# Four moves in the engine queues of a fused graph layer

### What is the reference?

```
h      = relu(bn2(conv17(relu(bn1(conv1(x))))) + x)      # convolution over the nodes, 17 taps
s      = x @ w_se.T + b_se                               # 3 columns
A      = exp(-|s_n - s_m|^2) * adj
x_nmp  = A @ relu(x @ w_msg.T + b_msg)
gi, gh = [h, x_nmp] @ w_ih.T + b_ih, x @ w_hh.T + b_hh
r, z   = sigmoid(gi_r + gh_r), sigmoid(gi_z + gh_z)
nn     = tanh(gi_n + r * gh_n)
out    = layernorm(x + (1 - z) * nn + z * x)
```

### What was edited?

Four places in the queues are exchanged; no instruction is added or taken out.

- TensorE, last chunk of a gate stage: the four transposes of chunk 2 (`turn`) stand ahead of the last part of z, not behind it.
- ScalarE, setup: the first copy of the shared bank stands ahead of the high half of the third tap sum.
- VectorE, mix stage: the second operand rows (`rows(g, 1)`) stand behind the late low halves and no longer at the front.
- VectorE, mix stage: the low part of the first sums (`sums_lo(g, 0)`) stands ahead of the last `base` and of the shifts, not behind the first two shifts.

```diff
@@ gates, TensorE
                 if k == 0 and not last:
                     conv1(g + 1, k)
+                if k == NC - 1 and not last:
+                    turn(g, k - 1, last)
                 part(z_bank, ICZ, ck, stop=True).then_inc(z_done, 1)
@@ gru_stage, TensorE
                         gates(g, k, last)
-                        if k >= 1:
+                        if k in (1, 2):
                             turn(g, k - 1, last)
@@ setup, ScalarE
             d_hi(0, 3)
+            shared(0, 0, 0, True)
             act.wait_ge(tapsum_ready, 3)
             sum_hi(2)
-            shared(0, 0, 0, True)
@@ mix_stage, VectorE
-                if not first:
-                    rows(g, 1)
                 if first:
                     rows(g, 0, first)
...
                 late_lo(g, 2)
                 mask(g, 0)
                 late_lo(g, 3)
+                rows(g, 1)
                 residual(prev, NC - 1)
...
                 norm_mean(2)
                 norm_mean(3)
+                sums_lo(g, 0)
                 base(g, 3, first)
                 norm_shift(prev, 0)
                 norm_shift(prev, 1)
-                sums_lo(g, 0)
                 norm_shift(prev, 2)
```

### What does the profiler show before the change?

One profiled execution on the slowest core, in us unless ns is written; L12 is line 12 of the kernel. 1 busy time (PEld: TensorE's weight loads), 2 busy tenths in 40 slices (PEclk: granted clock), 3 DMA queues, 4 the chain that ended last, 5 costly groups with the idle time before them and its releaser, 6 DMA issues.

```text
span 292.8 us, 5034 instructions
## 1 busy us (share of the span) xinstructions
PE 284.1 (97%) x1500; PEld 236.7 (81%) x1500; DVE 246.6 (84%) x690; ACT 202.9 (69%) x464; POOL 45.8 (16%) x79
## 2 busy tenths in 40 slices
PE   8999999999999999999999999999999999999991
PEld 5787788788887878988888888988888798888881
DVE  2799899979999989659999997749999997935795
ACT  2988656598884769478874869568885767725454
POOL 3000004201102070002201252001100334000113
PEclk9999999999999999999999999999999999999998
DMA  7602441451113122732213041542201041340003
GB/s 240 236 0 75 144 160 57 118 215 48 53 37 110 72 73 108 196 129 72 72 36 107 2 142 72 184 175 72 72 30 41 0 143 72 85 130 0 13 25 107
DMA packets 12256, 27.23 MB, mean 93 GB/s; under 512 B 1362, under 2 KB 2132, under 8 KB 12116
## 3 DMA queue, kind: packets, MB, share of 16 engines
q1 hardware_dynamic: 11956, 26.03, 26.7%
q10 hardware_dynamic: 288, 1.05, 1.1%
HBM read 22.88 MB, written 4.19 MB: 92 GB/s over the span
## 4 chain that ended last, share of the span: by engine, by line
PE 63%; DVE 25%; issue 5%; ACT 4%; DMA 1%; POOL 1%; DVEq 0%; SPq 0%; POOLq 0%
PE bank L389 61%; DMA x<-xt_dram 1%; DVE EF L1299 1%; DVE c_lo L1394 1%; DVE EF L1313 1%; PE bank L659 1%; PE bank L442 1%; DVE ec_lo L1269 1%; DVE H L1382 1%; DVE V_lo L1318 1%; ACT hn L998 1%; DVE cw_lo L1219 1%; DVE first L1409 1%; ACT H L762 1%; DVE x_lo L1248 1%
## 5 line engine op out<-in xcount | busy, mean ns | idle before, releaser
L389 PE MATMUL bank<-x_hi,w_hl 128*128 128x512 f32 (+1 forms) x122 | 44.5, 405 | 0.0
L389 PE MATMUL bank<-c_hi,w_hl 128*128 128x512 f32 (+1 forms) x98 | 35.6, 390 | 0.0
L389 PE MATMUL bank<-m_hi,w_hl 128*128 128x512 f32 (+1 forms) x74 | 27.6, 392 | 0.0
L1135 POOL TENSOR_TENSOR EF<-EF 128x132 f32<-128x132 f32 x12 | 6.5, 542 | 134.1 <-DVE EF L1308 134.1
L389 PEld LDWEIGHTS bank<-x_hi,w_hl 128*128 128x128 f32 x122 | 22.9, 188 | 5.0 <-DVE x_lo L1248 0.5
L873 ACT ACTIVATE xn<-xn,first 128x128 f32<-128x128 f32 x48 | 19.1, 484 | 7.7 <-DVE first L1429 7.7
L389 PE MATMUL bank<-T_hi,cw_hi 128*128 128x256 f32 (+1 forms) x71 | 23.7, 334 | 0.0
L389 PE MATMUL bank<-x_lo,w_hl 128*128 128x512 f32 (+1 forms) x61 | 23.7, 388 | 0.0
L389 PE MATMUL bank<-ec_hi,cw_hi 128*128 128x512 f32 x56 | 22.9, 409 | 0.1
L389 PEld LDWEIGHTS bank<-c_hi,w_hl 128*128 128x128 f32 x98 | 18.4, 188 | 4.5 <-DVE m_lo L1376 0.5
L389 PE MATMUL bank<-ec_hi,cw_lo 128*128 128x512 f32 x56 | 22.0, 393 | 0.0
(11 more groups left out here) (183 smaller groups left out, 832.1 us busy)
## 6 DMA issues: line engine op xcount, KB each, us to landing
adj<-adj_dram SPq DMA_DIRECT2D x16, 512.0 KB, 5.0
x<-xt_dram SPq DMA_DIRECT2D x16, 256.0 KB, 3.3
xn<-xn_dram SPq DMA_DIRECT2D x16, 256.0 KB, 4.9
out_dram<-xn SPq DMA_DIRECT2D x15, 256.0 KB, 2.1
xr<-xt_dram SPq DMA_DIRECT2D x12, 256.0 KB, 3.7
xn<-wcv_dram SPq DMA_DIRECT2D x1, 1024.0 KB, 7.6
xr<-xt_dram ACTq DMA_DIRECT2D x1, 768.0 KB, 6.3
EF<-wsm_dram SPq DMA_DIRECT2D x1, 512.0 KB, 3.2
```

The source lines that it names most:

```text
L389: return nc.tensor.matmul(out, lhs, rhs, start=start, stop=stop, skip_group_check=True)
L1135: nc.gpsimd.tensor_tensor(next_diff(k), even[:, :, 2:], odd[:, :, 0:HQ - 2], ALU.subtract).then_inc(odd_step, 1)
```

### How long did it take before?

| | |
|---|---|
| median of 3 runs | 295.41 us (295.4 to 295.77) |
| the profiled execution | 295.08 us, span 292.8 us |
| TensorE matmul, weight load | 284.1 us (97%), 236.7 us (81%) |
| VectorE | 246.6 us (84%) |
| ScalarE | 202.9 us (69%) |
| GpSimd | 45.8 us (16%) |
| chain of waits, by engine | PE 63%, DVE 25%, issue 5%, ACT 4% |

### What did the forecast say?

TensorE, busy 97% of the span, was taken to bound the kernel. Each of three mix stages loses 0.7 us, less 0.2 us gained at the start: 1.9 us slower, 297.3 us, range 295.9 to 298.3.

### Faster or slower?

Slower: a run takes 1.1% more time than it did.

The kernel after takes 298.37 us (median of 6 runs, 297.93 to 299.28); in the same comparison the kernel before takes 295.40 us. The ratio is 1.0106, interval 1.0093 to 1.0119: slower by about 3.0 us. The profiled execution has a span of 296.0 us, against 292.8.

A forecast was written before the change was run, and what follows sets the result against it.

The forecast's parts named there:

- the shift is made late twice over, and TensorE stalls for it: Mix stage: first sums' low part and last base precede the first shift, making it 0.6 us later; exponential's slack about 0.2 us.
- turning ahead of the last z part delays VectorE by 0.4 us: End of gate stage: transposes ahead of the last z part delay z, ScalarE's tanh and VectorE's difference by about 0.4 us.
- part of this delay might be absorbed, so 0.7 us for each stage: Second odd-tap products 0.8 us later, about 0.6 if part of the 0.4 us is absorbed; 0.7 us counted three times.
- the sooner first copy in the setup brings 0.2 us: Setup: the sooner first copy of the shared bank gains about 0.2 us, once.
- the first sums' low part comes 0.6 us sooner and saves 0.1 us: Mix stage: the first sums' low part, 0.6 us sooner, gives perhaps another 0.1 us.
- the wait for the late low halves ends: Ahead of the odd-tap products: moving the second operand rows ends TensorE's wait, 0.20 us by the row, up to 0.35 us.

### Why the forecast of a slowdown held and its size fell short

The main cause is shown. ScalarE's fifth exponential stands in its queue behind eight normalised rows, which wait for VectorE's first shift of the normalisation; the change made that shift late, and TensorE's second odd-tap products (`third(g, 2)`), which reuse the exponential's bank, waited 0.91 to 0.95 us for it in each of three mix stages. With this one exponential moved ahead of the rows, and VectorE as late as ever, the kernel took 294.86 us, a ratio of 0.9995 to the kernel before in place of 1.0106, and the wait was gone. About 0.5 us more is lost once, in the setup; this rests on the rows of the traces and not on a measured time.

The forecast of a slowdown held by its mechanism. Two terms of its sum failed: 0.7 us for each mix stage, which measured about 0.9 us, and a gain of 0.2 us from the sooner first copy, which measured a loss of 0.48 us.

- **That the shift is made late twice over, and TensorE stalls for it: right.** The forecast had 0.6 us from the operations ahead of the shift. It read this from the last `base` (0.57 us), which stood there already; the low part of the first sums, which alone was put ahead, takes as long (107.35 to 107.92), so that the size came out is luck. Measured from VectorE's last difference of the gate stage (`xr<-x,hn`) to the shift it is 20.64 us in place of 20.04: 0.60 us. With the low part of the first sums alone put back the kernel took 296.57 us, 1.0066 of the kernel before; not more came back, since TensorE then waited 1.01 us for that low part.
- **That turning ahead of the last z part delays VectorE by 0.4 us: right.** From TensorE's last messages of the gate stage to VectorE's difference it is 1.54 us in place of 1.10; with the transposes alone put back it is 1.10 us again, and the kernel took 296.83 us, 1.0061 of the kernel before.
- **That part of this delay might be absorbed, so 0.7 us for each stage: wrong, too small.** The forecast stood between 0.8 and 0.6, the latter if VectorE won time back. VectorE absorbed nothing. Each of the three stages lost about 0.9 us (the first 69.06 in place of 68.18 us, 0.88). The 0.60 + 0.44 us less a slack of 0.28 (the exponential ended 0.32 us ahead of these products before, and they follow it by 0.05 us after) give the 0.76 us by which the second odd-tap products start later behind the messages, so the 0.8 itself was nearly right. The other 0.12 us the forecast didn't have: it is TensorE getting under way again after the wait, as the twelve odd-tap products take 1.52 us (112.44 to 113.96) in place of 1.39 us (111.20 to 112.59). This term was mis-sized by 3 x 0.18 = 0.5 us.
- **That the sooner first copy in the setup brings 0.2 us: wrong, in sign.** The copy did let TensorE start its second product 0.36 us sooner. But it stands ahead of a high half of the weights, for which VectorE now waits 0.45 us (18.95). VectorE stays 0.49 us late until the end of the first mix stage (its pause of 1.0 us for the loads of x doesn't shrink, as the loads are issued behind VectorE's own results and moved by 0.48 us too), where TensorE waits 0.49 us for its last low part (58.01). The balance is 0.48 us lost. With the copy alone put back both waits were gone and the stretch from the setup (17.6 us) to the first messages of the gate stage took 42.67 us in place of 43.20, and 42.73 in the kernel before. The measured time doesn't confirm it: 297.88 us, a ratio of 1.0111 with an interval (1.0082 to 1.0140) too wide to show half a microsecond. The forecast priced the copy at TensorE alone, and left out VectorE, which is last at the end of that stage. From a gain of 0.2 to a loss of 0.48 us is 0.7 us, the larger of the two errors.
- **That the first sums' low part comes 0.6 us sooner and saves 0.1 us: wrong.** VectorE's delay of 0.44 us took back most of it. Behind TensorE's last messages the low part starts 21.01 us later in place of 21.29, only 0.28 us sooner, and TensorE, itself 0.46 us sooner, now waits 0.28 us for it ahead of the third masked sum (`bank<-z,msg`). This decides nothing in the kernel after, where the exponential binds behind it.
- **That the wait for the late low halves ends: right.** The first odd-tap products start without a wait and 0.46 us sooner after the messages. It was given back at the second ones, 14 us later. With the exponential out of the way a stage took 67.87 us, 0.31 us less than in the kernel before. That the moved operand rows brought this is read from the queue alone: no run puts them back.

The sum by what was measured is 0.48 + 3 x 0.88 = 3.1 us, where the forecast had 3 x 0.7 - 0.2 = 1.9 us and the times show 3.0 us.

The page "PSUM — Partial Sum Buffer" of the Trainium skill, in "Engine vs sequencer instructions", calls the queues of ScalarE and VectorE strict FIFO. By that rule a ready exponential can't pass a blocked row, and the trace agrees: with the exponential in front it ran at 107.74 us, when TensorE's product for it was done, while behind the rows it ran at 111.81. ScalarE stood idle there for 4.15 us; for about the last 0.8 of them, an estimate from the 107.74 and the 0.15 us by which that execution ran earlier, the exponential was ready.

### What carries over to other kernels?

A move up in a fixed queue is a move down for all that it passes. For each operation passed, ask what waits for it on the other engines, and how much slack that has, through to the next point where the busiest engine waits. A gain ahead of a wait for something that another engine sets is lost there, so look first for what stands blocked in a queue though its own input is ready: here one exponential. An early gain on the busiest engine also says nothing if a second engine is made late by more. A pause of that engine is no slack if what ends it, here a load, is itself started by that engine's earlier work.

### What was not expected of the hardware?

The idle time that a row shows for TensorE is less than what its wait costs. The rows show 0.91 us ahead of the second odd-tap products; taking the wait away shortened the stage by 1.19 us. The odd-tap matmuls are listed with 0.28 us each but start 0.12 us apart, so about 0.16 us of the true pause lies under the listed end of the last one, and the restart takes another 0.13 us (1.52 in place of 1.39 us for the same twelve). The granted clock was not part of it: over these twelve matmuls it is 1.00 of full speed, the 2.4 GHz level, in both kernels (111.2 to 112.6 us before, 112.4 to 114.0 after).
